# Four blocks of attention and mixture-of-experts on eight cores: five places where work changes its place in an engine's order

## The chip, the cores and the metric

The kernel runs on one Trainium2 chip, on all 8 of its cores. Each core takes two of the 16 sequences (256 tokens in all) through the whole network and shares nothing with the others, so the cores run the same program on different data. The metric is the device time in microseconds (us) of the slowest core. The engines of a core are TensorE (PE, with its weight loads as PEld), VectorE (DVE), ScalarE (ACT), GpSimd (POOL) and SyncE (SP, which here issues every transfer). They run their own streams of instructions in order and meet only at semaphores.

## The reference

Four pairs of an attention A0 to A3 and a feed-forward step F0 to F3, each on the layer-normed x and added to x:

```
x = x + attention_0(layernorm(x), ctx)         # 16 heads, then @ Wc.T + bc
x = x + moe_0(layernorm(x))                    # 8 experts of 176, top 2, softmax; shared 352
x = x + attention_1(layernorm(x), ctx)         # 32 heads of 8
x = x + moe_1(layernorm(x))                    # 32 experts of 128, top 8, grouped; shared 256
x = x + attention_2(layernorm(x), ctx)         # Wq, keys and values expanded from ctx, causal, Wout
x = x + ternary_ffn(layernorm(x))              # weights quantised in groups of 64, rms norm
x = x + attention_3(layernorm(x), ctx)
x = x + moe_3(layernorm(x))                    # 8 experts of 176, top 2, sigmoid; shared 352
```

The quantiser of the sixth line is elementwise except for one mean over 64 rows: `scale = clip(mean(|w|), 1e-8)`, `q = clip(round(w / scale), -1, 1)`, weight `q * scale`. All inputs are float32: x is 16 x 128 x 256, ctx 16 x 128 x 64.

## The kernel before

Tokens lie in two tiles (t = 0, 1) of 128, in X. A product that needs more than the fast matmul's precision is made of a high part (the value rounded by a cast) and a low part (the rest, by a subtraction): for streamed weights ACT casts WS to WH (L664) and POOL subtracts to WL (L543, two instructions to a block).

**The experts** (F0, F1, F3: 14, 34 and 14 blocks of 128 hidden columns; F2: 8). For block i, PE makes gate and up (L1475, L1477; L1472 in F2), ACT takes silu of the gate (L795), DVE multiplies (`mul`, L1123, into AV). In F0 and F3 blocks from 2 on are then weighed by their expert's share: the shares are turned and spread with SEL8, a matrix of ones and zeros (L1492), and DVE multiplies again (`weigh`, L1130). `down` multiplies AV with the down weights (L1518, in F1 L1516) and counts S.dn. PE's up product of block i waits for mul(i - 2), whose bank it writes; in F0 DVE puts the routing of the tokens (`route(2)`: L945 to L993, small chained operations of 16 columns) between mul(0) and mul(1).

In F1 each down product goes to a bank of its own and DVE adds it to X with the token's weight (`add`, L1155, two instructions); down(i) waits for add(i - 2), which frees its bank (S.y). DVE's order in step i is mul(i), then add(i - 3). The last two are added by L1201, tile by tile, and the next norm begins behind it.

In F2 ACT squares AV (L801) and casts it to AH (`hidden_high`, L803), DVE makes AL (`low`, L1136) and sums the squares (`gather`, L1141), PE makes down from both (L1501, L1502, the last three blocks L1542, L1543). The sum of squares goes through PE (L1525, L1528), DVE (L1214) and POOL (L647), and its root scales the result as it is added to X (L1226).

`last_downs` makes the last three down products of F0, F2 and F3 for tile 0 and then for tile 1 (L1549), so that tile 0 can be added (`finish`, L1229) while tile 1 is made. After F3, `out` is stored tile by tile.

**Attention** is written out by a list of events (`order`), which every engine walks in the same order and of which it does its own part. A unit n (0 to 3) is a sequence and half of its heads. T turns its queries (PE L1354; copy by ACT L733), F makes products for the maxima (PE L1367, reduced by DVE L1086), R turns the queries again with the maxima in them (PE L1354; copy L740), S makes scores (L1378 and L1380 in A2) and ACT's exp (L747), P the values (L1393), O turns the result back (L1428) and DVE divides it (L1098, L1101). T, R, O and the quantiser's Qs write two banks, B4 and B5, in turn: each waits until the one before the last has been read (`turned`).

**The quantiser** of F2's weights works in 12 chunks of 512 columns beside other work. Qa and Qg are ACT's absolute value and sign (L718, L721), Qs is PE's sum over 64 rows with GROUP (L1342) and DVE's scale from it (L1051). POOL makes a difference and a sum (L574, L577), and Qk is the rest on DVE (L1058, L1064, L1068). Chunks 10 and 11 lie in A2; `with_quant` spreads four places over the list from event `start` on: Qa, Qg of 10; Qs of 10 with Qa, Qg of 11; Qk of 10 with Qs of 11; Qk of 11.

**POOL's constants.** `group_ones` makes GROUP (L590, L593), `whose_units` makes WHOSE by four selections and SEL8 from it by one cast of 1792 columns (L553 to L561). Both stand between the splits of the sixth and seventh weight block, at the start of F0.

Of the kernel before, what the change touches and what calls it, by code (L numbers as in the profile page):

```python
# [22 lines left out]
NT = 2  # L23
# [87 lines left out]
def with_second_product(stages):  # L111
# [14 lines left out]
         "A1": with_others(with_quant(order(4), range(TQ_F0, TQ_F0 + TQ_A1), 4), [("H", i, 0) for i in F1_EARLY], 18, 12),  # L126
         "A2": with_quant(with_second_product(order(2)), range(BEFORE_A2, N_TQ), 0), "A3": with_others(order(4), [("H", i, 0) for i in F3_EARLY], 8, 12)}

# [116 lines left out]
def build(nc, x, ctx, lw, bias_c, bias_r, bias_g, wb, qw, out):  # L245
    stack = ExitStack()
    with stack:
# [109 lines left out]
        def tokens(t):  # L357
            return bass.ts(t, P)
# [94 lines left out]
        def _(pool):  # L453
# [156 lines left out]
            for t in range(NT):  # L610
                root(0, t)
            values("A0")
            for idx in range(SPLIT_IN_A0):
                split_low(idx)
# [11 lines left out]
            split_low(SPLIT_IN_A0)  # L626
            group_ones()
            split_low(SPLIT_IN_A0 + 1)
            whose_units()
            for idx in range(SPLIT_IN_WC, RING):  # L630
# [28 lines left out]
        def _(act):  # L659
# [130 lines left out]
            def experts(f):  # L790
# [6 lines left out]
                def hidden_high(i):  # L797
                    n = f.step + i
                    act.wait_ge(S.mul, n + 1)
                    ge(act, S.sg, i - 2)  # L800
                    nc.scalar.activation(SQ_SUM[:] if i == 0 else SQ[:, i % 2], AV[:, n % HELD], ACT.Square).then_inc(S.sq, 1)  # L801
                    ge(act, S.dn, n - 2)
                    nc.scalar.copy(AH[:, n % 3], AV[:, n % HELD]).then_inc(S.ah, 1)  # L803

# [62 lines left out]
        def _(dve):  # L867
# [249 lines left out]
            def experts(f, to_stats=None):  # L1117
# [14 lines left out]
                def low(i):  # L1132
                    n = f.step + i
                    dve.wait_ge(S.ah, i + 1)
                    ge(dve, S.dn, n - 2)
                    nc.vector.tensor_tensor(AL[:, n % 3], AV[:, n % HELD], AH[:, n % 3].bitcast(F32), ALU.subtract).then_inc(S.al, 1)  # L1136
# [31 lines left out]
                for i in range(f.n):  # L1168
                    late = [b for b in BETWEEN[i] if b < i] if weighed(f) else []
                    for b in late:  # L1170
                        weigh(b)
                    mul(i)
                    if weighed(f):
# [9 lines left out]
                    if f is F1:  # L1183
                        if i < 4:
                            route(i + 2)
                        if i >= LAG + 1:
                            add(i - LAG - 1)
# [78 lines left out]
        def _(pe):  # L1266
# [175 lines left out]
            def experts(name):  # L1442
# [88 lines left out]
                def last_downs():  # L1531

                    for t in range(NT):
                        for i in range(f.n - 1 - LAG, f.n):
# [156 lines left out]
```

## Time and profile before

| what | value |
| --- | --- |
| median of 3 runs (lowest, highest) | 317.06 us (316.56, 318.42) |
| the profiled execution: its own time | 315.59 us |
| the profiled execution: span of its slowest core (5) | 313.9 us (cores 313.1 to 313.9) |
| mean granted TensorE clock, every core | 0.995 |
| busy: PE, PEld | 294.1 (94%), 242.1 (77%) us |
| busy: DVE, ACT, POOL | 203.9 (65%), 158.9 (51%), 129.6 (41%) us |
| DMA, mean share of 16 engines; moved | q1: 36.4%; 29.76 MB |

The span runs from the first to the last instruction of a core; the execution's own time has 1.7 us around it, and is 1.47 us below the median of the runs. In the timeline a row is a run of like instructions: start, duration, engine, line, output<-input, shape, and in brackets how long the engine stood idle before and what ended that. A busy PE at 94% contains products that only keep its clock up (L1279), so its share alone does not say how much could be gained.

Stages lie at: A0 8 to 26, F0 32 to 71, A1 72 to 102, F1 107 to 190, A2 196 to 220, F2 227 to 240, A3 243 to 272, F3 276 to 311 us.

### The profile page before, as it was taken

Reading aid. Unit: us, or ns where it says so; the run is one execution under the profiler, and the core shown is the slowest. Engines: PE = TensorE matmul, PEld = TensorE weight load, DVE = VectorE, ACT = ScalarE, POOL = GpSimd, SP = SyncE. Lnnn points to the kernel's source line nnn. Section 1 sums busy time; section 2 is a strip of 40 time slices with the busy share of each in tenths; the row PEclk is TensorE's granted clock in tenths of the full one; section 3 lists DMA queues with packets and bytes.
Section 4 is the critical chain, followed back from the end, with each engine's and each line's share of the span. In section 5 each row is a group of like instructions: output and inputs, shape, how many; then the busy total and the mean of one; then the engine's idle time right before and its main releaser. Section 6 shows DMA issues by size and latency. Waiting matters only on the chain.

```text
span 313.9 us, 6213 instructions; the slowest of 8 cores (313.1 to 313.9 us)
## 1 busy us (share of the span) xinstructions
PE 294.1 (94%) x2102; PEld 242.1 (77%) x2102; DVE 203.9 (65%) x527; ACT 158.9 (51%) x338; POOL 129.6 (41%) x218
## 2 busy tenths in 40 slices
PE   6798989999999999999999998999999999999996
PEld 4656988886555799999999986777798555699994
DVE  4645765798943476989989876564576865444232
ACT  3694553762686534566664433566274477343410
POOL 5094985892130016877756562050102221003600
PEclk9999999999999899999999999999999999999999
DMA  6564362865031006677778883000000031003200
GB/s 149 186 142 146 103 158 67 219 180 133 0 102 33 1 19 163 177 200 198 191 173 212 200 205 82 2 2 0 0 3 1 2 100 36 0 5 99 69 0 33
DMA packets 21038, 29.76 MB, mean 95 GB/s; under 512 B 2832, under 2 KB 11408, under 8 KB 20880
## 3 DMA queue, kind: packets, MB, share of 16 engines
q1 hardware_dynamic: 21008, 29.37, 36.4%
q8 instruction: 17, 0.28, 0.4%
q14 instruction: 13, 0.11, 0.1%
HBM read 29.10 MB, written 0.26 MB: 94 GB/s over the span
## 4 chain that ended last, share of the span: by engine, by line
PE 78%; DVE 8%; ACT 6%; issue 5%; DMA 1%; POOL 1%; SPq 0%; DVEq 0%; ACTq 0%; POOLq 0%
PE B L1475 18%; PE B L1516 9%; PE B L1477 9%; PE B L1518 5%; PE B L1279 5%; PE B L1393 4%; PE B L1376 4%; PE B L1367 4%; PE B L1354 3%; PE B L1428 2%; PE B L1472 2%; DVE QX L1086 2%; PE B L1335 1%; DMA X<-x 1%; PE B L1492 1%
## 5 line engine op out<-in xcount | busy, mean ns | idle before, releaser
L543 POOL TENSOR_TENSOR WL<-WS,WH 128x256 fp32r<-128x256 f32 x124 | 89.1, 743 | 87.2 <-ACT WH L664 86.5
L1475 PE MATMUL B<-XT,WH 128*128 128x256 f32 x496 | 110.6, 303 | 1.3 <-DVE AV L1123 1.3
L1475 PEld LDWEIGHTS B<-XT,WH 128*128 128x128 f32 x496 | 82.8, 191 | 3.3 <-DVE AV L1123 1.5
L795 ACT ACTIVATE SIL<-B 128x256 f32<-128x256 f32 x70 | 27.0, 385 | 76.6 <-PE B L1475 73.1
L1477 PE MATMUL B<-XT,WL 128*128 128x256 f32 x248 | 65.2, 284 | 0.0
L1123 DVE TENSOR_TENSOR AV<-B,SIL 128x256 f32<-128x256 f32 x70 | 29.4, 422 | 34.6 <-PE B L1475 30.0
L1477 PEld LDWEIGHTS B<-XT,WL 128*128 128x128 f32 x248 | 47.6, 192 | 1.1
L1086 DVE TENSOR_REDUCE QX<-B 128x4 fp32r<-128x512 f32 x48 | 31.5, 688 | 15.1 <-PE B L1367 14.4
L664 ACT CAST WH<-WS 128x512 fp32r<-128x512 f32 x62 | 37.7, 617 | 0.0
L1516 PE MATMUL B<-WD,AV 128*128 128x256 f32 x136 | 34.9, 380 | 0.5 <-DVE X L1155 0.5
L747 ACT ACTIVATE EX<-B 128x512 f32<-128x512 f32 x48 | 29.0, 604 | 12.5 <-PE B L1376 8.3
L1279 PE MATMUL B<-KS_A,IDENTR 128*128 128x512 f32 (+1 forms) x124 | 34.6, 397 | 0.0
L479 POOL TENSOR_TENSOR RS<-VE,HALF 128x1 f32<-128x1 f32 x16 | 9.1, 570 | 51.7 <-DVE VE L883 51.7
L1155 DVE SCALAR_TENSOR_TENSOR X<-B,WGT,X 128x256 f32<-128x256 f32 x60 | 26.0, 474 | 0.1
L1516 PEld LDWEIGHTS B<-WD,AV 128*128 128x128 f32 x136 | 23.2, 189 | 3.0 <-DVE AV L1123 0.9
L1279 PEld LDWEIGHTS B<-KS_A,IDENTR 128*128 128x128 f32 x124 | 21.2, 189 | 4.3 <-issue 1.6
L1354 PE MATMUL B<-IDENT,QX 128*128 128x128 f32 x128 | 19.5, 276 | 3.7 <-ACT KS_A L676 1.9
L1518 PE MATMUL B<-WD,AV 128*128 128x256 f32 x88 | 21.9, 379 | 0.0
L1393 PE MATMUL B<-EX,VU_A 128*32 128x128 f32 x384 | 20.4, 285 | 0.7 <-ACT EX L747 0.7
L1354 PEld LDWEIGHTS B<-IDENT,QX 128*128 128x128 f32 x128 | 14.8, 140 | 7.6 <-ACT KS_A L676 2.4
L1376 PE MATMUL B<-QXT,KS_A 128*128 128x512 f32 x40 | 19.7, 492 | 1.0 <-ACT QXT L740 1.0
L1367 PE MATMUL B<-KS_A,QXT 128*128 128x512 f32 (+1 forms) x48 | 16.6, 398 | 1.6 <-ACT QXT L733 0.6
(191 smaller groups left out, 438.2 us busy)
## 6 DMA issues: line engine op xcount, KB each, us to landing
WS<-wb SPq DMA_DIRECT2D x62, 256.0 KB, 3.6
WD<-wb SPq DMA_DIRECT2D x62, 128.0 KB, 3.9
QA<-qw SPq DMA_DIRECT2D x12, 256.0 KB, 4.9
LW<-lw SPq DMA_DIRECT2D x1, 1072.0 KB, 9.8
X<-x SPq DMA_DIRECT2D x2, 128.0 KB, 3.1
out<-X SPq DMA_DIRECT2D x2, 128.0 KB, 2.0
BC<-bias_c SPq DMA_DIRECT2D x1, 128.0 KB, 9.5
CTX<-ctx SPq DMA_DIRECT2D x1, 64.0 KB, 2.2
```

Of the source, the lines that this page charges most:

```text
L543: last = nc.gpsimd.tensor_tensor(WL[:, idx % RING, cols], WS[:, idx % RAW, cols], WH[:, idx % RING, cols].bitcast(F32), ALU.subtract)
L664: nc.scalar.copy(WH[:, idx % RING], WS[:, idx % RAW]).then_inc(S.whi, 1)
L1086: nc.vector.tensor_reduce(maxima, of_step, AX, ALU.max).then_inc(S.mx, 1)
L1123: nc.vector.tensor_tensor(AV[:, n % HELD], B[2 + n % 2][:, 0:T], SIL[:, n % 3], ALU.mult).then_inc(S.mul, 1)
L1279: nc.tensor.matmul(bank[:, 0:of.shape[1]], by, of, start=True, stop=True)
L1354: last = nc.tensor.transpose(bank[:, tokens(j)], QX[:, n, tokens(j)].bitcast(F32), IDENT[:])
L1376: last = nc.tensor.matmul(B[2 + s % 2][:], KS1[a.keys][:, n, tokens(s)], QXT2[:, n % 2], start=True, stop=True)
L1393: last = nc.tensor.matmul(B[6 + n % 2][bass.ts(j, STRIP), tokens(s)], values_of, EX[:, (q0 + s) % 4, tokens(j)], start=True, stop=True, sk ...
L1475: last = nc.tensor.matmul(bank[:, 0:T], WH[:, k, at], x, start=first, stop=final)
L1477: nc.tensor.matmul(bank[:, 0:T], WL[:, k, at], x, start=False, stop=False)
L1516: last = nc.tensor.matmul(B[4 + n % 2][:, bass.ts(t, D)], hidden, WD[:, idx % RING], start=True, stop=True)
L1518: last = nc.tensor.matmul(B[6 + t][:, 0:D], hidden, WD[:, idx % RING], start=i == 0, stop=i == f.n - 1)
```

## The change

1. `whose_units` and `group_ones` are called in A0, ahead of the first split, behind a wait for DVE's second low part of the queries (S.qlo at 2), and no longer at F0's start.
2. In F1's last step DVE does add(30) ahead of mul(33) and not behind it.
3. In A2's list the places of chunks 10 and 11 are spread from event 8 on and not from event 0.
4. The high part of F2's last block is made by DVE, in front of its low part, and not by ACT. `low` asks for the down products first and for AH after that.
5. F3's last three down products go block by block, both tiles of one block together, and tile 0's signal comes with the last block.

```diff
-         "A2": with_quant(with_second_product(order(2)), range(BEFORE_A2, N_TQ), 0), "A3": ...
+         "A2": with_quant(with_second_product(order(2)), range(BEFORE_A2, N_TQ), 8), "A3": ...
...
             values("A0")
+            pool.wait_ge(S.qlo, 2)
+            whose_units()
+            group_ones()
             for idx in range(SPLIT_IN_A0):
                 split_low(idx)
...
             split_low(SPLIT_IN_A0)
-            group_ones()
             split_low(SPLIT_IN_A0 + 1)
-            whose_units()
             for idx in range(SPLIT_IN_WC, RING):
...
-                    ge(act, S.dn, n - 2)
-                    nc.scalar.copy(AH[:, n % 3], AV[:, n % HELD]).then_inc(S.ah, 1)
+                    if i < f.n - 1:
+                        ge(act, S.dn, n - 2)
+                        nc.scalar.copy(AH[:, n % 3], AV[:, n % HELD]).then_inc(S.ah, 1)
...
                 def low(i):
                     n = f.step + i
+                    ge(dve, S.dn, n - 2)
+                    if i == f.n - 1:
+                        dve.wait_ge(S.mul, n + 1)
+                        nc.vector.tensor_copy(AH[:, n % 3], AV[:, n % HELD]).then_inc(S.ah, 1)
                     dve.wait_ge(S.ah, i + 1)
-                    ge(dve, S.dn, n - 2)
...
+                    if f is F1 and i == f.n - 1:
+                        add(i - LAG - 1)
                     mul(i)
...
-                        if i >= LAG + 1:
+                        if LAG + 1 <= i < f.n - 1:
                             add(i - LAG - 1)
...
                 def last_downs():
 
+                    if f is F3:
+                        for i in range(f.n - 1 - LAG, f.n):
+                            idx = f.w + i
+                            pe.wait_ge(S.sw, routed_at(f, i) + 1)
+                            pe.wait_ge(DSEM[idx % RING], 16 * (idx // RING + 1))
+                            for t in range(NT):
+                                last = nc.tensor.matmul(B[6 + t][:, 0:D], AV[:, (f.step + i) % HELD, tokens(t)], WD[:, idx % RING],
+                                                        start=False, stop=i == f.n - 1)
+                                if t == 0 and i == f.n - 1:
+                                    last.then_inc(S.half, 1)
+                            last.then_inc(S.dn, 1)
+                        return
```

On **POOL** at F0's start, before, from the split of the sixth weight block on:

```order
L543 TENSOR_TENSOR WL<-WS,WH 128x256 [waits whi,group]
L543 TENSOR_TENSOR WL<-WS,WH 128x256
L553 MEMSET WHOSE 128x112
L556 MEMSET WHOSE 32x112 [waits const]
L557 AFFINE_SELECT WHOSE<-WHOSE 32x112 [waits const]
L559 AFFINE_SELECT WHOSE<-WHOSE 32x112 [waits const]
L556 MEMSET WHOSE 32x112 [waits const]
L557 AFFINE_SELECT WHOSE<-WHOSE 32x112 [waits const]
L559 AFFINE_SELECT WHOSE<-WHOSE 32x112 [waits const]
L561 CAST SEL8<-WHOSE 128x1792 [waits const]
L543 TENSOR_TENSOR WL<-WS,WH 128x256 [waits whi]
```

With the change they stand in A0, behind the copy of its values:

```order
L491 COPY VU_A0<-CTX 128x8x16
L553 MEMSET WHOSE 128x112 [waits qlo]
L556 MEMSET WHOSE 32x112 [waits const]
L557 AFFINE_SELECT WHOSE<-WHOSE 32x112 [waits const]
L559 AFFINE_SELECT WHOSE<-WHOSE 32x112 [waits const]
L556 MEMSET WHOSE 32x112 [waits const]
L557 AFFINE_SELECT WHOSE<-WHOSE 32x112 [waits const]
L559 AFFINE_SELECT WHOSE<-WHOSE 32x112 [waits const]
L561 CAST SEL8<-WHOSE 128x1792 [waits const]
L590 MEMSET GROUP 128x128
L593 MEMSET GROUP 64x64 [waits group] x2
L543 TENSOR_TENSOR WL<-WS,WH 128x256 [waits whi,group]
```

All eight instructions of WHOSE and SEL8 and the three of GROUP stand ahead of the first split now; at F0's start only splits are left.

On **DVE** in A2, from the second half of unit 1's maxima to the first result, before (QS from B5 is chunk 10's scale, QS from B4 chunk 11's):

```order
L1051 TENSOR_SCALAR QS<-B5 128x512 [waits q_k,q_sum]
L1086 TENSOR_REDUCE QX<-B0 128x4 [waits f]
L1086 TENSOR_REDUCE QX<-B1 128x4 [waits f]
L1058 TENSOR_TENSOR QM<-QD,QU 128x512 [waits q_out,q_d]
L1064 TENSOR_TENSOR QM<-QM,QS 128x512 [waits q_m,q_r]
L1068 TENSOR_TENSOR WQ<-QM,QG 128x512 [waits q_g,q_k]
L1051 TENSOR_SCALAR QS<-B4 128x512 [waits q_k,q_sum]
L1086 TENSOR_REDUCE QX<-B0 128x4 [waits f]
L1086 TENSOR_REDUCE QX<-B1 128x4 [waits f]
L1098 RECIPROCAL RD<-B5 128x8 [waits tb]
```

The same stretch with the change (lines are two higher):

```order
L1088 TENSOR_REDUCE QX<-B0 128x4 [waits f]
L1088 TENSOR_REDUCE QX<-B1 128x4 [waits f]
L1053 TENSOR_SCALAR QS<-B5 128x512 [waits q_k,q_sum]
L1088 TENSOR_REDUCE QX<-B0 128x4 [waits f]
L1088 TENSOR_REDUCE QX<-B1 128x4 [waits f]
L1060 TENSOR_TENSOR QM<-QD,QU 128x512 [waits q_out,q_d]
L1066 TENSOR_TENSOR QM<-QM,QS 128x512 [waits q_m,q_r]
L1070 TENSOR_TENSOR WQ<-QM,QG 128x512 [waits q_g,q_k]
L1053 TENSOR_SCALAR QS<-B4 128x512 [waits q_k,q_sum]
L1100 RECIPROCAL RD<-B5 128x8 [waits tb]
```

Chunk 10's scale stands behind unit 2's maxima now, and its three last operations and chunk 11's scale stand behind unit 3's maxima, where they stood ahead of them.

On **PE** a transpose of the queries with their maxima (R) whose bank was last written by a chunk waits for that chunk's scale (q_s). This is the piece with R of unit 3, behind the scores of unit 2, with the change:

```order
L1385 MATMUL B2<-MK,IDENTR 128x512 [waits ex,k2own,q2]
L1387 MATMUL B2<-QXT2,KS2 128x128 x4
L1361 MATMUL B4<-IDENT,QX 128x128 [waits q_s,mx]
L1361 MATMUL B4<-IDENT,QX 128x128 x3
L1400 MATMUL B7<-EX,VU_A2 32x128 [waits ex]
```

R of unit 3 writes B4, which chunk 11's sum holds until DVE has read it; this wait stood there before too. R of unit 1 waited for chunk 10's scale (q_s) before and waits for q2 now; R of unit 2 waited for q2 and waits for q_s now.

## Rows read from the trace of the kernel before

**Rows 1.** The page: the chain that ended last, its shares by engine
```profile
PE 78%; DVE 8%; ACT 6%; issue 5%; DMA 1%; POOL 1%; SPq 0%; DVEq 0%; ACTq 0%; POOLq 0%
```

**Rows 2.** Timeline, start of F0: start us, us, engine line op, idle before
```profile
34.79 0.20 POOL L553 MEMSET WHOSE<- 128x112 f32 x1
...
36.89 1.68 POOL L561 CAST SEL<-WHOSE 128x1792 fp32r<-128x1792 f32 x1
36.96 1.64 DVE L985 TENSOR_TENSOR R<-R,R 128x16 f32<-128x16 f32 x1
...
38.53 4.18 POOL L543 TENSOR_TENSOR WL<-WS,WH 128x256 fp32r<-128x256 f32 x6
...
38.63 0.66 DVE L992 CAST WTS<-R 128x16 fp32r<-128x16 f32 x1
...
39.90 0.74 DVE L1123 TENSOR_TENSOR AV<-B,SIL 128x256 f32<-128x256 f32 x2
...
40.36 0.39 PE L1475 MATMUL B<-XT,WH 128*128 128x256 f32 x1 [1.26 <-DVE AV L1123]
```

**Rows 3.** Line 985, F0's and F3's: ns min/median/max
```profile
L985 DVE TENSOR_TENSOR R<-R,R x2: 174/908/1641, 37.0 to 279.6; 128x16 f32<-128x16 f32 x2
```

**Rows 4.** Timeline, start of A0
```profile
7.34 0.33 POOL L491 COPY VU_A<-CTX 128x128 f32<-128x128 f32 x1
7.44 0.34 DVE L887 TENSOR_SCALAR XN<-X,MV,RS 128x128 f32<-128x128 f32 x1
...
8.07 0.29 DVE L1042 TENSOR_TENSOR QX<-XN,QX 128x128 fp32r<-128x128 f32 x1
...
12.16 0.29 DVE L1042 TENSOR_TENSOR QX<-XN,QX 128x128 fp32r<-128x128 f32 x1
...
15.65 5.67 POOL L543 TENSOR_TENSOR WL<-WS,WH 128x256 fp32r<-128x256 f32 x8 [7.98 <-ACT WH L664]
```

**Rows 5.** Timeline, end of F1
```profile
186.97 0.43 DVE L1123 TENSOR_TENSOR AV<-B,SIL 128x256 f32<-128x256 f32 x1 [1.08 <-PE B L1475]
...
187.31 1.85 DVE L1155 SCALAR_TENSOR_TENSOR X<-B,WGT,X 128x256 f32<-128x256 f32 x4
...
188.32 2.08 PE L1516 MATMUL B<-WD,AV 128*128 128x256 f32 x8 [0.52 <-DVE X L1155]
```

**Rows 6.** Timeline, A2
```profile
204.81 0.63 PE L1354 MATMUL B<-IDENT,QX 128*128 128x128 f32 x4 [0.61 <-DVE QS L1051]
...
207.72 0.42 DVE L1058 TENSOR_TENSOR QM<-QD,QU 128x512 bf16<-128x512 bf16 x1
...
209.41 0.69 DVE L1051 TENSOR_SCALAR QS<-B 128x512 bf16<-128x512 f32 x1
...
211.57 0.69 DVE L1086 TENSOR_REDUCE QX<-B 128x4 fp32r<-128x512 f32 x1 [0.88 <-PE B L1367]
...
212.73 0.63 PE L1354 MATMUL B<-IDENT,QX 128*128 128x128 f32 x4
```

**Rows 7.** Timeline, end of F2
```profile
237.97 0.42 DVE L1136 TENSOR_TENSOR AL<-AV,AH 128x256 fp32r<-128x256 f32 x1
...
239.02 0.36 PE L1542 MATMUL B<-WQ,AH 128*128 128x256 f32 x1
...
240.09 0.48 DVE L1226 SCALAR_TENSOR_TENSOR X<-B,RI,X 128x256 f32<-128x256 f32 x1 [0.67 <-POOL RI L647]
```

**Rows 8.** Timeline, end of F3
```profile
307.81 3.13 PE L1549 MATMUL B<-WD,AV 128*128 128x256 f32 x12
...
308.94 1.59 PEld L1549 LDWEIGHTS B<-WD,AV 128*128 128x128 f32 x8 [0.51 <-DVE AV L1130]
...
310.97 0.42 DVE L1229 TENSOR_TENSOR X<-B,X 128x256 f32<-128x256 f32 x1 [0.87 <-PE B L1549]
```

**Rows 9.** Windows: us, each engine's busy us (count), PEclk, DMA share, GB/s
```profile
37.50:40.90 3.40, 2.14 (x15) 1.83 (x14) 3.07 (x5) 1.42 (x3) 3.40 (x5) 1.00 0.09 30
106.80:110.20 3.40, 3.40 (x17) 3.40 (x18) 1.41 (x5) 1.89 (x3) 0.00 (x0) 0.50 0.02 5
```

More of the change, by code:

```diff
@@ L126 @@
          "A1": with_others(with_quant(order(4), range(TQ_F0, TQ_F0 + TQ_A1), 4), [("H", i, 0) for i in F1_EARLY], 18, 12),
-         "A2": with_quant(with_second_product(order(2)), range(BEFORE_A2, N_TQ), 0), "A3": with_others(order(4), [("H", i, 0) for i in F3_EARLY], 8, 12)}
+         "A2": with_quant(with_second_product(order(2)), range(BEFORE_A2, N_TQ), 8), "A3": with_others(order(4), [("H", i, 0) for i in F3_EARLY], 8, 12)}
 TURNED = {a: [e[:2] for e in ORDER[a] if e[0] in ("T", "R", "O", "Qs")] for a in ORDER}
```

## The prediction, made before the changed kernel was run

> **What bounds the kernel now.** I began with the chain of waits that ended last: 78% of it is TensorE's work, 8% VectorE's, 6% ScalarE's, 1% POOL's [rows 1]. So an edit is worth what it takes from a wait of TensorE, or from the short chains on VectorE between two stages. The change touches five places; I read the timeline at each and then the granted clock. Two of the places show a wait of TensorE that the edit is aimed at (1.26 us in F0, 0.52 us at the end of F1), one a wait of 0.61 us in A2, one of 0.51 us at the very end, and the last place, in F2, none. The sum is made against the profiled execution's own 315.59 us; the median of the runs shown is 1.47 us above it, and I carry differences over to it unchanged. About 0.5%, 1.6 us, is what a measurement of this kernel can tell from no change.
>
> **1. The selector matrix.** In F0 the cast that makes SEL8 ran on POOL from 36.89 for 1.68 us. A multiplication of 16 columns on VectorE, L985, was issued at 36.96 and took 1.64 us [rows 2]; the same instruction in F3, where no cast stands beside it, takes 0.174 us [rows 3]. The two small operations behind it took 0.66 us beside a POOL subtraction, the second like the first [rows 2]. So here a VectorE operation on SBUF operands waits until the POOL instruction that reads SBUF is over. All this is the routing between mul(0) and mul(1); mul(1) began at 39.90, and TensorE, which waits for it, stood idle 1.26 us [rows 2]. Without the cast, L985 is 1.47 us shorter. But the eight instructions from 34.79 on are gone from POOL too, so that the splits of blocks 6 and 7, which ran behind the cast, now run beside the routing. Each of its four operations with SBUF operands can lose what L992 loses today, 0.5 us (0.66 against the 0.17 of L985 alone). Today's loss is 1.47 + 0.5 + 0.5 = 2.45 us. I follow the queue: POOL's splits of 0.7 us each (4.18 us in six), free to start about 36.0 when ScalarE has cast block 6, meet L950 (0.35 lost), L985 (0.1), L992 and L993 (0.5 each), 1.4 us in all. Mul(1) comes 1.05 us earlier. **Gain 1.05 us**; at least 0.45 (four losses of 0.5), at most the whole wait, 1.26.
> What it costs where it goes: in A0 the wait is met when VectorE's second low part ends, 8.07 + 0.29 = 8.36 [rows 4]. WHOSE took 36.89 - 34.79 = 2.1 us [rows 2], so the cast runs from about 10.5 to 12.2, and GROUP behind it. POOL has nothing else until its first split at 15.65, before which it idled 7.98 us [rows 4]: that cover is 3 us longer than the work, and no split comes later. VectorE's next subtraction from two SBUF operands starts at 12.16 [rows 4], just as the cast ends. Its scaling of 128 columns ran 7.44 to 7.78 in its usual 0.34 us beside a POOL copy at 7.34 to 7.67 [rows 4], so I take it as unhindered: cost 0, and at most 0.6 us if it waits for the cast after all.
> The Trainium skill (SBUF — State Buffer, section "SBUF: two separate sides") says that the second pair of ports is an exclusive lock between the two engines, held for a whole instruction, and that VectorE needs it in a two-port mode or with two SBUF inputs. By that rule the trace agrees for L985; the scaling would have to wait too if it ran in a two-port mode, which is a rival below.
>
> **2. F1's last additions.** Mul(33) began at 186.97 after 1.08 us of idling, and behind it four additions ran to 189.16; TensorE waited 0.52 us for the first pair, and made the last two down products from 188.32 on [rows 5]. The last one needs the second pair. Add(30) needs down(30), which is long done, and its two instructions, 0.87 us, fit into the 1.08 us. Then add(31) does not wait for add(30) but only for down(31), done when TensorE began to wait (188.32 - 0.52 = 187.8), and ends at 188.7: 0.45 us earlier. TensorE's last product, VectorE's last additions and A2 all follow it. **Gain 0.45 us**, between 0.3 and the 0.52 of the wait. Behind mul(33) nothing is queued that TensorE wants earlier; if add(30) overran, mul(33) would slip by no more than 0.1.
>
> **3. The chunks in A2.** R of unit 1 at 204.81 waited 0.61 us for chunk 10's scale, which shared its bank [rows 6]. That wait goes. But F of unit 2 next to it needs ScalarE's copy, so I count 0.3 of it (bounds 0 and 0.61). In return VectorE has chunk 10's last operations and chunk 11's scale behind unit 3's maxima, as the order of VectorE shows. Today the three operations take from 207.72 to 209.41, 1.69 us, the scale 0.69, all done at 210.10; R of unit 3 starts at 212.73 without a wait [rows 6]. With the change they start when the last maxima end: 211.57 - 0.3 + 0.69 = 211.96; the scale runs from 213.65 to 214.34; R of unit 3, which writes that bank, comes at about 214.4 and not at 212.73. Nothing fills TensorE's queue in front of it: the values of unit 1, the rest of unit 2 and all of unit 3 stand behind it in order. The later waits are covered: the result of unit 1 on VectorE comes at about 218.5, and TensorE asks for it only behind unit 3. POOL's part of a chunk and ScalarE's two operations lie where both have idle time. **Loss 1.65 us**, between 1.35 (all 0.61 arrive) and 1.95 (none does). This is the largest term, and the one against the change.
>
> **4. F2's last high part.** VectorE began its last low part at 237.97; TensorE used it at 239.02 [rows 7]. A cast of 128 x 256 is not shown on VectorE; it costs at least nothing, and no more than the 0.42 us of the subtraction of that shape [rows 7]. At 0.42 the low part ends at 238.8, still ahead of 239.02. The chain to A3 goes through the sum of squares and POOL's root, for which VectorE waited until 240.09 [rows 7], and no step of that has moved; ScalarE's saved cast ends in idle time. **0**, at most 0.1 lost.
>
> **5. F3's end.** Twelve instructions of the last down products began at 307.81, and the weight load waited 0.51 us for the last weighing at 308.94 [rows 8]. Block by block, eight of them (1.75 us: 3.13 less 0.5 is 0.22 for each of twelve) lie ahead of the last block, which is ready then: no wait, and the last product ends 0.25 us earlier, with it the addition at 310.97 and the second store. The first tile's addition moves 0.6 us later, to just ahead of the second, and its store still goes out first. **Gain 0.25 us**, between 0 (the two stores, now 0.4 us apart, hinder each other) and 0.3.
>
> **Sum**: -1.05 - 0.45 + 1.65 + 0 - 0.25 = -0.10 us: 315.5 against the profiled 315.59, 317.0 for the median. The bounds of the terms give -1.0 to +1.5 with all of them at one end; about 316.2 to 318.2 for this case alone.
>
> **The rivals.**
> *The wait in A2 does not arise* (VectorE is done with chunk 11 in time, or others fill in). For it: TensorE does not wait there today [rows 6]. Against it: the order of both engines. Then 3 brings 0.3 and the sum is -2.05: 315.0.
> *F1's slow stretch goes.* From 106.80 to 110.20 the granted clock was 0.50, 1.2 and not 2.4 GHz, and TensorE was busy throughout [rows 9]: some 1.7 us lost. What preceded it were small products with waits, and 1 and 2 move everything in time. If an earlier start of F1 escapes it on all cores: 317.0 - 1.7 = 315.3. Against it: every core has it (one such stretch in 313.9 us is the mean clock of 0.995 that each shows), and a shift of 1 us changes little of what lies ahead.
> *The clock falls in A2*, the case on the slow side: at R of unit 3 TensorE now stands idle 1.65 us. If the clock is granted at half for as long as in F1, and TensorE is bound by it, that costs up to 1.7 us more: 318.7. It decides if this wait is more than the clock bears here; the 1.26 us in F0 it bore, at 1.00 with TensorE busy 2.14 of 3.40 us [rows 9], and this one is 0.4 us longer. The Trainium skill (TensorE: Matmul & The Clock Gate, Part 4) says that transposes do not count as TensorE being busy as other products do; by that A2, half made of them, is the more exposed.
> *The cast stands in VectorE's way in A0*: the scaling of unit 2's queries, just ahead of 12.16, waits for it, 0.6 us at most: 317.6.
>
> **How the numbers follow.** My forecast 0.66; no wait in A2 0.08; F1's slow stretch gone 0.08; clock falling in A2 0.10; cast in the way 0.08. The first two rivals are faster by over 0.5%, the third is slower, the rest within. With the tails of my own case that is faster 0.15, same 0.75, slower 0.10. The predicted time is 317.0; the range reaches to the fast rivals at 315.3 and nearly to the slow one, 318.6.
>
> **What would show it.** In the profile after: (1) L985's successor in F0 at 0.2 to 0.7 us and TensorE's wait for mul(1) at 0.2 us or gone, the first split in A0 not later than 15.7 us; (2) no wait for X ahead of the last two down products of F1; (3) no wait for the scale at R of unit 1, and one of 1.5 to 1.9 us at R of unit 3; (4) the sum of squares' chain unchanged, the wait of TensorE for AL at most 0.1; (5) twelve down products in one piece. I am wrong if the wait in (3) is under 1 us, if the granted clock differs from before in any stretch of A2 or F1, or if F0 gains under 0.5 us.

## The result, and the profile after

The changed kernel took **318.44 us** (median of 20 runs, 317.83 to 338.08), the kernel before 316.84 us beside it (20 runs, 315.69 to 350.16). The ratio is 1.0058, 95% interval 1.0045 to 1.0072: slower by 0.58%. (On some executions of every kernel one die is disturbed and the time some per cent longer; the ratios and the counts below leave these out, and as runs 5 to 8 had hardly any others, no verdict is drawn from their times and only their stages at full clock are read.) I had forecast no difference (-0.10 us); by the ratio it is 1.8 us. The time lies in the range I gave, the sign was wrong.

Spans and granted clocks of the profiled run:

```profile
core 0: 315.7 us, clock 0.984
core 1: 315.8 us, clock 0.983
core 2: 314.7 us, clock 0.988
core 3: 315.4 us, clock 0.984
core 4: 316.7 us, clock 0.978
core 5: 314.6 us, clock 0.989
core 6: 314.5 us, clock 0.989
core 7: 316.0 us, clock 0.983
```

Before, all eight cores had 0.995 and 313.1 to 313.9 us. This is the view to read first: not one core has the clock on which my sum was made, and there are three different ones. A stretch of 3.4 us at half clock takes 3.4 / 2 / 315 = 0.0054 from a core's mean, so 0.995 is one such stretch, 0.989 two, 0.984 three, 0.978 four. Core 0, A2, on TensorE (line numbers of this kernel: L1361 is the transposing of queries, T and R):

```profile
208.89 0.56 PE L1387 MATMUL B<-QXT,KS 128*128 128x128 f32 x4
210.93 0.63 PE L1361 MATMUL B<-IDENT,QX 128*128 128x128 f32 x4 [1.48 <-DVE QS L1053]
...
212.19 0.94 PE L1387 MATMUL B<-QXT,KS 128*128 128x128 f32 x4
```

The new wait of 1.48 us at R of unit 3 is there, ended by chunk 11's scale. Just behind it the same four products of L1387 take 0.94 us where they took 0.56. The windows of core 0 say why (columns as in [rows 9]):

```profile
103.00:106.40 3.40, 2.85 (x24) 2.59 (x24) 1.46 (x4) 1.75 (x5) 0.11 (x1) 1.00 0.01 2
106.40:109.80 3.40, 3.40 (x30) 3.40 (x30) 2.33 (x16) 1.76 (x4) 0.00 (x0) 1.00 0.02 5
206.00:213.00 7.00, 5.52 (x51) 4.04 (x49) 4.27 (x9) 2.78 (x6) 3.22 (x3) 0.94 0.01 2
213.00:217.00 4.00, 4.00 (x28) 2.87 (x27) 1.53 (x4) 1.57 (x3) 0.48 (x1) 0.50 0.00 0
217.00:222.00 5.00, 5.00 (x29) 3.33 (x29) 1.00 (x4) 2.62 (x5) 0.00 (x0) 0.50 0.00 0
```

TensorE stood idle 1.48 of the 7 us from 206, and from 212.2 to 222.4 its clock was granted at 0.50 (1.2 instead of 2.4 GHz). The half-clock stretch that F1 had before [rows 9] is gone on this core: 1.00 from 106.40 on. On core 5 it was the other way round, with the same wait of 1.48 us:

```profile
105.40:108.80 3.40, 3.40 (x20) 3.40 (x20) 2.03 (x9) 1.89 (x3) 0.00 (x0) 0.59 0.02 5
209.00:216.00 7.00, 5.52 (x60) 3.90 (x59) 4.54 (x10) 2.92 (x6) 2.55 (x2) 1.00 0.00 0
216.00:222.00 6.00, 5.82 (x43) 4.16 (x43) 2.15 (x9) 3.56 (x8) 0.00 (x0) 1.00 0.00 0
276.40:279.80 3.40, 3.40 (x19) 3.40 (x18) 2.27 (x16) 1.77 (x3) 0.00 (x0) 0.54 0.02 5
```

F1's stretch stayed, A2 kept its full clock, and a new half-clock stretch came at F3's start. Cores 0, 1, 3, 4 and 7 have the 10.2 us in A2 and none in F1 (core 4 also one of 3.4 us in F0); cores 2 and 6 look like core 5.

To see the edits apart from the clock I took the starts of the statistics that open each stage (BATCH_NORM_STATS2), core by core, against the same core before. What each stretch added, in us:

| | up to F0 | F0 | F1 | A2 | from A2's end on | core's whole span |
|---|---|---|---|---|---|---|
| core 0 (clock falls in A2) | +0.11 | -1.11 | -1.96 | +5.44 | -0.35 | +2.14 |
| core 5 (clock falls at F3) | -0.43 | -1.05 | -0.42 | +1.61 | +1.01 | +0.69 |
| forecast | 0 | -1.05 | -0.45 | +1.65 | -0.25 | -0.10 |

(What lies ahead of F0 differs by up to 0.8 us, to either side, from core to core in every kernel; A1 adds under 0.05.)

Core 5 is the forecast, term by term, to within 0.05 us until the clock falls at F3's start. Core 0 shows what the clock makes of it: 1.96 - 0.45 = 1.5 us from F1's stretch that went, and 5.44 - 1.6 = 3.8 us from A2's that came.

The other places. VectorE in F0, core 0, beside POOL's splits:

```profile
36.89 0.26 DVE L987 TENSOR_TENSOR R<-R,R 128x16 f32<-128x16 f32 x1
37.18 0.65 DVE L994 CAST WTS<-R 128x16 fp32r<-128x16 f32 x1
37.86 0.67 DVE L995 TENSOR_TENSOR WTS<-R,WTS 128x16 fp32r<-128x16 f32 x1
38.45 0.74 DVE L1125 TENSOR_TENSOR AV<-B,SIL 128x256 f32<-128x256 f32 x2
```

L987 took 1.64 us before [rows 2] and takes 0.26 us. The two behind it lose 0.5 us each beside POOL's subtractions, as I had counted, and mul(1) starts right behind them. TensorE's wait for it is 0.24 us where it was 1.26 us [rows 2]:

```profile
38.92 0.39 PE L1482 MATMUL B<-XT,WH 128*128 128x256 f32 x1 [0.24 <-DVE AV L1125]
```

A0 on core 4, VectorE's scaling:

```profile
11.31 0.89 DVE L889 TENSOR_SCALAR XN<-X,MV,RS 128x128 f32<-128x128 f32 x1
```

and POOL's cast and first split:

```profile
10.29 1.68 POOL L561 CAST SEL<-WHOSE 128x1792 fp32r<-128x1792 f32 x1
...
15.54 2.15 POOL L543 TENSOR_TENSOR WL<-WS,WH 128x256 fp32r<-128x256 f32 x3 [2.95 <-ACT WH L665]
```

The cast ran to 10.29 + 1.68 = 11.97. The scaling, issued at 11.31, took 0.89 us, to 12.20, where such a scaling takes 0.34 us [rows 4]: it was held until the cast was over. Nothing came of it: on this core F0 began within 0.1 us of its time. The split begins at 15.54 here; on the same core before it was 15.40, and on the others with the change it comes between 15.2 and 15.4. The end of F1 on core 0, and the end of F3:

```profile
185.90 1.10 PE L1523 MATMUL B<-WD,AV 128*128 128x256 f32 x4 [0.20 <-DVE X L1160]
...
309.92 2.75 PE L1546 MATMUL B<-WD,AV 128*128 128x256 f32 x12
```

The wait ahead of the last down products of F1 is 0.20 us where it was 0.52 [rows 5], and the twelve of F3 run in one piece in 2.75 us where they took 3.13 with a wait inside [rows 8]. In F2 the high part now on VectorE took 0.29 us (core 5, a cast from 237.73, the subtraction from 238.05), and the high product that uses it began at 238.78, within 0.1 us of its old place in the stage [rows 7].

### The profile page after: what moved, and what is told of

Its sections match the earlier page's. It is cut to its first block, busy times and chain, and to the rows that moved or that the text cites. A ratio compares the mean times of both kernels' runs of the same rounds, so it can differ in the third digit from the quotient of the medians.

```text
span 316.7 us, 6213 instructions; the slowest of 8 cores (314.5 to 316.7 us)
## 1 busy us (share of the span) xinstructions
PE 298.8 (94%) x2102; PEld 245.8 (78%) x2102; DVE 202.0 (64%) x528; ACT 158.7 (50%) x337; POOL 130.1 (41%) x218
## 4 chain that ended last, share of the span: by engine, by line
PE 78%; DVE 8%; ACT 6%; issue 5%; DMA 1%; POOL 1%; SPq 0%; DVEq 0%; ACTq 0%; POOLq 0%
PE B L1482 18%; PE B L1523 9%; PE B L1484 9%; PE B L1286 6%; PE B L1525 5%; PE B L1400 4%; PE B L1383 4%; PE B L1374 4%; PE B L1361 3%; PE B L1435 2%; PE B L1479 2%; DVE QX L1088 2%; PE B L1342 1%; DMA X<-x 1%; PE B L1307 1%
## 5 line engine op out<-in xcount | busy, mean ns | idle before, releaser
L1286 PE MATMUL B<-KS_A,IDENTR 128*128 128x512 f32 (+1 forms) x124 | 35.7, 407 | 0.0
L1361 PE MATMUL B<-IDENT,QX 128*128 128x128 f32 x128 | 19.4, 276 | 3.7 <-DVE QS L1053 1.5
L1400 PE MATMUL B<-EX,VU_A 128*32 128x128 f32 x384 | 21.2, 294 | 0.7 <-ACT EX L748 0.7
L1361 PEld LDWEIGHTS B<-IDENT,QX 128*128 128x128 f32 x128 | 14.8, 140 | 7.6 <-issue 2.9
```

Source lines behind the costliest of these rows:

```text
L1286: nc.tensor.matmul(bank[:, 0:of.shape[1]], by, of, start=True, stop=True)
L1361: last = nc.tensor.transpose(bank[:, tokens(j)], QX[:, n, tokens(j)].bitcast(F32), IDENT[:])
L1400: last = nc.tensor.matmul(B[6 + n % 2][bass.ts(j, STRIP), tokens(s)], values_of, EX[:, (q0 + s) % 4, tokens(j)], start=True, stop=True, sk ...
```

## The experiments

Theory: the late chunks cost the 1.6 us wait, and that idle time makes the clock fall in A2, 3.8 us more on the cores where it does, less the 1.5 us of F1's stretch; the other edits give back 1.75 us. Rival: what moves the clock is the shift of the stages by edits 1 and 2, and the chunks add their 1.6 us only.

Every run lists the span and the mean clock of each core, so one launch gives eight pairs. I sorted these pairs by the number of half-clock stretches, (1 - clock) x span x 2 / 3.4, rounded; a stretch of 10.2 us counts as three. Cores with three or more (half of those of the changed kernel, 4 of 152 of the first row) are left out of the three columns of spans. The span of cores without any tells what the order of work is worth, the mean number what the clock does with it. Number of runs in brackets, times in us:

| kernel | half-clock stretches per core | span with none | with one | with two | mean core | slowest core, mean |
|---|---|---|---|---|---|---|
| before, beside 1 to 4 (19) | 1.41 | 312.19 | 313.25 | 314.52 | 313.83 | 315.85 |
| changed (18, not beside them) | 2.61 | - | 313.28 | 314.73 | 315.28 | 316.88 |
| 1 chunks at their old place (7) | 1.12 | 310.24 | 311.85 | 313.02 | 312.02 | 313.96 |
| 2 late chunks alone (4) | 3.25 | - | 315.25 | 316.75 | 317.85 | 319.92 |
| 3 scale first (7) | 2.29 | 311.62 | 312.87 | 314.69 | 314.78 | 316.97 |
| 4 filled wait (11) | 1.30 | 312.09 | 313.30 | 314.95 | 313.89 | 315.56 |
| before, beside 9 to 12 (21) | 1.31 | 312.36 | 313.37 | 314.49 | 313.76 | 315.54 |
| 9 edits 4 and 5 (11) | 1.50 | 312.06 | 313.18 | 314.12 | 313.65 | 315.21 |
| 10 as 1, again (12) | 1.11 | 310.28 | 311.83 | 313.32 | 311.97 | 313.53 |
| 11 filled turns (4) | 0.25 | 310.57 | 311.12 | - | 310.71 | 311.80 |
| 12 F0 filled too (4) | 0.44 | 310.51 | 311.56 | - | 310.97 | 311.90 |

The first two rows hold the answer in short: at the same number of stretches the changed kernel is within 0.2 us of the one before (313.28 against 313.25 with one, 314.73 against 314.52 with two), near the -0.10 us of the sum, and it has 1.2 stretches more on the mean core. The first column also says that the kernel before has no fixed stretch: over 19 executions its cores have none, one, two or four, and the profile before, in which every core has F1's and no other, is one case of these.

**1. The chunks at their old place**, the rest of the change kept:

```
-         "A2": with_quant(with_second_product(order(2)), range(BEFORE_A2, N_TQ), 8),
+         "A2": with_quant(with_second_product(order(2)), range(BEFORE_A2, N_TQ), 0),
```

> The changed kernel with A2's chunks at their old place, all other edits kept. Theory (the late chunks cost 1.6 us at R of unit 3, and the clock falls in A2 because of that wait; the other edits give back about 1.75 us): faster than before by 1.4 to 1.9 us, ratio 0.994 to 0.9955, no half-clock stretch in A2 on any core, F1's stretch of 3.4 us kept on most cores. Rival (the shift by the selector matrix and by F1's last additions moves the stages against the clock, and the chunks have no part in it): stretches of half clock in A2 or at F3's start are still there on several cores, and the ratio is 1.000 or more.

Ratio 0.9921 (0.9866 to 0.9975), a little more than the theory had; the span without half-clock stretches is 1.95 us shorter than before. No core has a half-clock stretch in A2, so the shift of the other edits does not bring the clock down there. F1's stretch stayed on three cores only, not on most; F0's start has one on five. Three have one at F3's start, which the rival had named; but run 9, which has neither late chunks nor edits 1 and 2, has it on two, so it does not belong to the shift. The number of stretches fell a little (1.41 to 1.12), it did not rise.

**2. The late chunks alone**, the same line with 8, in the kernel before:

> The kernel before with A2's chunks eight events later and nothing else. Theory: slower than before by 1.6 us where the clock does not fall, and by 1.6 + 3.8 - 1.5 = 3.9 us where A2 falls to half clock for 10 us and F1's stretch goes, so a ratio between 1.005 and 1.013, with the wait of 1.5 to 1.6 us at R of unit 3 on all eight cores. Rival (the clock falls in A2 only with the shift of the other edits): 1.6 us on every core, ratio 1.005, clock traces as before.

Ratio 1.0114 (1.0057 to 1.0170), from four runs. R of unit 3 waits 1.48 us on all eight cores. The stage A2 is 1.6 us longer on cores 0, 1 and 4, which keep their clock there, and 5.43 to 5.55 us longer on cores 2, 3, 5, 6 and 7, which do not. F1's stretch is not tied to this: cores 2 and 7 have it as well as A2's, cores 1 and 4 have neither. Core 3, in windows around the wait:

```profile
211.00:214.00 3.00, 1.52 (x19) 1.15 (x17) 2.36 (x6) 0.70 (x2) 0.83 (x1) 1.00 0.00 0
214.20:224.30 10.10, 10.10 (x62) 7.21 (x60) 2.81 (x9) 4.58 (x9) 1.51 (x2) 0.50 0.00 0
```

TensorE is idle for half of the 3 us around R, then busy without a gap at half clock for 10 us. This edit alone brings both the wait and the half-clock stretch; the other four are not needed for either.

**3. The scale first.** In each event of the chunks VectorE takes the newer chunk's scale ahead of the older one's three operations:

```
-                res += [(q, chunks[j - late], 0) for q, late in (("Qk", 2), ("Qs", 1), ("Qa", 0), ("Qg", 0))
+                res += [(q, chunks[j - late], 0) for q, late in (("Qs", 1), ("Qk", 2), ("Qa", 0), ("Qg", 0))
```

> The changed kernel in which, at each event of the chunks, VectorE takes the scale of the newer chunk ahead of the last three operations of the older one. Theory (PE at R of unit 3 waits for the bank that chunk 11's scale frees, and that stands behind 1.6 us of chunk 10's work): the wait of 1.5 us is gone or under 0.3 us, A2 takes what it took before, no half clock in A2, and the kernel is 1.4 to 1.9 us faster than before (ratio 0.994 to 0.9955). Rival (the late place itself costs, by chunk 11's rest or by VectorE's total work): a wait of over 1 us turns up at another instruction of A2 and the ratio stays over 1.000.

The theory missed, and the rival's sign came: the wait at R is gone, and there is one nearly as long a little later. TensorE, core 2, and VectorE in the same stretch:

```profile
209.78 0.63 PE L1361 MATMUL B<-IDENT,QX 128*128 128x128 f32 x4
...
213.32 0.44 PE L1435 MATMUL B<-IDENT,OT 128*128 128x128 f32 x2 [1.38 <-DVE AO L1103]
```

```profile
208.95 0.68 DVE L1053 TENSOR_SCALAR QS<-B 128x512 bf16<-128x512 f32 x1
209.55 0.41 DVE L1060 TENSOR_TENSOR QM<-QD,QU 128x512 bf16<-128x512 bf16 x1
210.07 1.19 DVE L1066 TENSOR_TENSOR QM<-QM,QS 128x512 bf16<-128x512 bf16 x1
211.29 1.53 DVE L1070 TENSOR_TENSOR WQ<-QM,QG 128x512 fp32r<-128x512 bf16 x1
212.75 0.20 DVE L1100 RECIPROCAL RD<-B 128x8 f32<-128x8 f32 x1
212.97 0.29 DVE L1103 TENSOR_TENSOR AO<-B,RD 128x128 f32<-128x128 f32 x1
```

Unit 0's copy-out (L1100, L1103) frees the bank into which unit 1's result is turned, and it stands behind chunk 10's operations. These now run beside POOL's two operations for chunk 11, which the earlier scale released, and take 3.1 us instead of 1.5. A2 is 1.46 and 1.48 us longer than before on cores 5 and 2, and on the six other cores the clock fell there, for 6.8 us on five and 10.2 us on one. Ratio 1.0032 (1.0000 to 1.0064). The rival's reason was another, chunk 11's rest or VectorE's total; run 5 tells them apart.

**4. The wait filled.** The changed kernel, with work of no use in it:

```
                     elif stage == "R":
+                        if a.name == "A2" and n == 3:
+                            keep_clock(6, B[6], IDENTR[:], KS1["A1"][:, 0])
                         pe.wait_ge(S.mx, a.step + (n + 1) * a.ng)
```

> The changed kernel with six more 512-column matmuls of no use ahead of R of unit 3, 0.24 us each at full clock, so 1.45 us that cover the wait of 1.48 us without shortening it. Theory (the wait makes the clock fall): R of unit 3 starts at the same time, and the half clock of 10 us in A2 is gone on cores 0, 1, 3, 4 and 7, so 3.8 us less than the changed kernel on those, and F1's stretch of 3.4 us is either back (1.5 us) or not; ratio to before 0.999 to 1.001. Rival (the clock falls in A2 for what comes after the wait, the light stretch of A2's last two units): half clock in A2 as in the changed kernel, ratio 1.005 to 1.006.

Core 0:

```profile
209.38 1.61 PE L1286 MATMUL B<-KS_A,IDENTR 128*128 128x512 f32 x6
211.02 0.63 PE L1361 MATMUL B<-IDENT,QX 128*128 128x128 f32 x4
```

```profile
206.00:213.00 7.00, 6.97 (x66) 4.88 (x64) 4.27 (x9) 3.01 (x7) 3.18 (x4) 1.00 0.01 2
213.00:217.00 4.00, 4.00 (x49) 2.77 (x42) 2.03 (x6) 2.36 (x6) 0.59 (x1) 1.00 0.00 0
```

R starts at 211.02, as late as in the changed kernel (210.93); A2 is 1.59 to 1.65 us longer than before on every core; and no core has a half-clock stretch in it. The ratio is 1.0010 (0.9984 to 1.0037), the stretches per core 1.30, the spans 312.09, 313.30 and 314.95 us with none, one and two, against 312.19, 313.25 and 314.52 before. That the first pair differs by just the -0.10 us of my sum is luck, as the other two do not. A2's work behind R is the same as in the changed kernel, so that work alone does not let the clock fall: TensorE's idle time at R is needed for it.

**5. Chunk 10 behind unit 0's copy-out**, with the scale first as in 3:

```
+ORDER["A2"].remove(("Qk", 10, 0))
+ORDER["A2"].insert(ORDER["A2"].index(("O", 0, 0)) + 1, ("Qk", 10, 0))
```

> The late chunks once more, with the newer chunk's scale first and chunk 10's last three operations moved behind the copy-out of unit 0 on VectorE. The run with the scale first had shown the wait at O of unit 1 instead (1.38 us, ended by unit 0's copy-out, which stood behind chunk 10's operations). Theory now (the cost of the late chunks is where chunk 10's operations stand in VectorE's row, ahead of something that PE's next bank needs, and not that they are late): neither R of unit 3 nor O of unit 1 waits over 0.3 us, A2 takes within 0.3 us what it took before, no half clock in A2, and the ratio to before is that of the changed kernel with the chunks at their old place, 0.992 to 0.996. Rival (VectorE's total in A2's second half is too much wherever it stands): a wait of 1 us or more at R of unit 3, or at O of a later unit, and a ratio of 1.000 or more.

Core 5, TensorE through R and the values behind it, and VectorE:

```profile
211.51 0.56 PE L1390 MATMUL B<-QXT,KS 128*128 128x128 f32 x4
211.96 0.63 PE L1364 MATMUL B<-IDENT,QX 128*128 128x128 f32 x4
212.51 0.43 PE L1403 MATMUL B<-EX,VU_A 128*32 128x128 f32 x8
```

```profile
211.13 0.68 DVE L1056 TENSOR_SCALAR QS<-B 128x512 bf16<-128x512 f32 x1
211.73 0.20 DVE L1103 RECIPROCAL RD<-B 128x8 f32<-128x8 f32 x1
211.96 0.29 DVE L1106 TENSOR_TENSOR AO<-B,RD 128x128 f32<-128x128 f32 x1
212.16 1.16 DVE L1063 TENSOR_TENSOR QM<-QD,QU 128x512 bf16<-128x512 bf16 x1
```

No wait at R or at O, and no half clock in A2 on any core. A2 took 0.04 to 0.07 us more than before on cores 4 to 7, though the chunks are as late as in the change. Its cost is thus the place of three operations in VectorE's row, not their lateness.

**6. The selector matrix alone**, the calls of whose_units() and group_ones() moved as in the change:

> The kernel before with the selector matrix and the chunks' ones made in A0, and nothing else. Theory (the parts add up, and the clock has its own count of slow stretches): F0's milestones come 1.05 us earlier on cores without a slow stretch ahead of them, the spans of cores with the same number of slow stretches fall by 0.9 to 1.2 us, ratio about 0.9965. Rival (a shift of 1 us alone moves stages into A2's slow stretch): half clock in A2 on some core.

F0 is 1.03 to 1.11 us shorter on the six cores without a half-clock stretch at its start; the two with one gain 0.06 and 0.12. No half-clock stretch in A2.

**7. F1's last additions alone**, the add ahead of mul as in the change:

> The kernel before with the last additions of F1 placed ahead of its last product, and nothing else. Theory: the spans of cores with the same number of slow stretches fall by 0.3 to 0.6 us, ratio about 0.9985, which the five rounds may not tell from none; the wait of PE's transposes for the query stage at F1's end is as it was, and F1 ends 0.45 us earlier. Rival (the addition now holds the last product): less than 0.2 us, with a wait of PE's last downs for the product.

TensorE's down products at the end run without the wait [rows 5], twelve in one piece on core 5:

```profile
188.68 3.60 PE L1518 MATMUL B<-WD,AV 128*128 128x256 f32 x12
```

Their 0.30 us each, and the F1 of all cores here, are those of a clock granted at 0.81 for stretches of 4.7 to 15.1 us, of which I tell below; they hide a gain of 0.45 us, so this run decides nothing. The gain stands on the length of F1 in the others. On cores with one half-clock stretch of 3.4 us in it, as before, F1 is 0.42 to 0.47 us shorter in the changed kernel and in runs 1, 3, 4 and 10, which have this edit, and 0.00 to 0.04 us shorter in runs 2 and 9, which do not.

**9. Edits 4 and 5 alone** (F2's high part, F3's last downs):

> The kernel before with F2's last high part on VectorE and F3's last downs block by block, and nothing else. Theory: the stage of F2 as before within 0.1 us and the end 0.25 us earlier, so spans of cores with the same number of slow stretches fall by 0.1 to 0.4 us and the ratio is 0.998 to 1.001. Rival (F3's new order of the last downs gains nothing, since finish waits for both tiles anyway): 0.0 us.

Ratio 0.9986 (0.9963 to 1.0009). Spans 0.30, 0.19 and 0.37 us shorter with no, one and two stretches; the ratio's interval holds 1. The stage itself is sharper: from F3's first statistics to the end of the last addition before took 46.20 us on every core (46.19 to 46.21), and the cores of this run without a stretch there take 45.82, which is 0.38 us less. So the rival (no gain) does not fit. What follows, the second store, lasts 2.2 to 2.7 us from case to case, with the edit and without.

**8, 10, 11 and 12. Filling the turns.** Run 1 beats both kernels and still has 1.1 half-clock stretches per core, some of them at the turns of F1 and F3, where the normed x is transposed at the start of the stage and TensorE waits for the second tile. Runs 8 and 11 are one kernel, run 1's with this:

```
                 for t in tiles:
+                    if t and name in FIRST_TILE_EARLY:
+                        keep_clock(2, B[1], IDENTR[:], KS1["A1"][:, 0])
                     res = router_bank(name)[:, bass.ts(t, n)]
```

> The changed kernel with the chunks at their old place, and two more 512-column matmuls of no use in the 0.55 us in which PE waits for the second tile at F1's and at F3's turn. Theory (the slow stretches at 105 to 109 us and 274 to 280 us come from PE's light work at those two turns): the stretches there are gone or rarer, the mean number of slow stretches per core falls from 1.1 to under 0.8, the span of a core without any is the same as without the matmuls within 0.2 us, and the median is 0.5 to 1.5 us under that of the same kernel without them. Rival (they come from the router's narrow matmuls, 0.11 us each, which the fill doesn't change): same count within 0.2, same time.

> The changed kernel with A2's chunks at their old place once more, beside the two kernels with more matmuls of no use, on one chip. Theory: faster than before by 1.7 to 2.3 us in the spans of cores with the same number of slow stretches, ratio 0.992 to 0.995, and 1.0 to 1.5 slow stretches of 3.4 us per core, at F0's start, F1's turn and F3's turn.

> The chunks at their old place, and two more 512-column matmuls of no use ahead of the second tile's router products at F1's and F3's turn. Where this kernel was run first, every core of one die had other stretches, at 0.81 of full clock in F1, so its count could not be told from its neighbour's. Theory: no stretch of half clock at 105 to 109 us or at 274 to 283 us on any core, some at F0's start, so 0.2 to 0.7 slow stretches per core, and 0.5 to 1.5 us under the kernel without them in the median. Rival: same count and same time.

In run 8 none of the eight cores had a half-clock stretch at F1's or F3's turn, where runs 5, 6 and 7, on the same chip, had 4, 6 and 7 of them. Run 10 repeated run 1 (median 314.87 us, ratio 0.9934, 0.9901 to 0.9967). Beside it run 11 took 313.73 us, before 317.18 us, ratio **0.9876** (0.9840 to 0.9912), which is faster than before by 1.2%. Core 0 of run 10 and core 1 of run 11 from F1's turn on:

```profile
102.00:105.40 3.40, 2.85 (x18) 1.83 (x16) 1.77 (x6) 1.66 (x5) 0.55 (x1) 1.00 0.03 7
105.40:108.80 3.40, 3.40 (x18) 3.40 (x18) 1.18 (x4) 1.89 (x3) 0.00 (x0) 0.50 0.00 0
```

```profile
102.00:105.40 3.40, 3.40 (x19) 2.12 (x18) 1.84 (x6) 1.67 (x5) 0.55 (x1) 1.00 0.03 7
105.40:108.80 3.40, 3.40 (x30) 3.40 (x30) 1.87 (x9) 2.28 (x4) 0.00 (x0) 1.00 0.00 0
```

The 0.55 us of idling in the first window is filled, and the second is at full clock. The count fell from 1.11 to 0.25 per core. Cores without a stretch are 0.3 us longer (310.57 against 310.28), a little more than the 0.2 I allowed in run 8; that the matmuls cost this is not shown, as F1 without a stretch is no longer with them (2.0 us shorter than before, against 1.94 to 1.96 in run 10). The slowest core gains 313.53 - 311.80 = 1.7 us.

> As the last, and two more 256-column matmuls of no use between the two parts of the second tile's router products in F0, 0.12 us each, on PE's path. Theory (F0's stretch at 33 us comes from the light work of its turn as well): F0 0.25 us longer, no stretch of half clock on any core outside the last 3 us, and 0 to 1 us less in the median than without them, since the slowest of eight cores sets the time. Rival: the stretch at 33 us stays as often as it was, and the kernel is 0.25 us slower.

The rival won: four of eight cores have F0's stretch (one in run 11's profile), F0 is 0.2 us longer as expected, and the median was 314.25 us, 0.5 us over run 11's, which four runs each do not separate. Whether the added work was too little or at the wrong point is not shown.

## Why the prediction was wrong, point by point

**1, the selector matrix**: right. -1.05 forecast, -1.03 to -1.11 measured alone and in the change, by the mechanism named. In A0 the rival's step happened (the cast held the scaling by 0.55 us) and cost nothing, since what it fed was not waited for; I had priced it at up to 0.6. On a core whose F0 falls to half clock the gain is nearly lost (core 4: -0.06).

**2, the additions**: right. -0.45 forecast, -0.42 to -0.47 by the length of F1 in four kernels with the edit. Alone not resolved.

**3, the chunks**: the wait's place was right, and the stage is 1.60 to 1.66 us longer, against 1.65. The wait itself, 1.48 us, lies just under the 1.5 to 1.9 that I had asked for.

**4 and 5**: 0 and -0.25 forecast; together -0.19 to -0.37 in the spans of run 9. F3's end gave 0.38 us, in run 9 as in the change, more than my upper bound of 0.3, so this term was sized too small.

The bounds of the five terms add up to -0.7 to +1.3 us (+1.9 with the cast in the way), and not to -1.0 to +1.5 as I wrote; the forecast does not hang on it.

**What failed is the clock.** I carried the one half-clock stretch per core over unchanged, from a single profile, and gave a fall in A2 a chance of 0.10, because a wait of 1.26 us in F0 had left the clock alone [rows 9]. The runs show that the same 1.48 us in A2 brings it down on five cores of eight, alone (run 2) as in the change, and not at all when filled (run 4). Its size was wrong as well: I took F1's 3.4 us stretch and 1.7 us; here it was 10.2 us and 3.8 us. In the profile of the change F1's stretch is gone on just those cores (-1.5 us), which leaves 2.3 us, and on the other cores one at F3's start takes 1.5 us (47.33 us from F3's statistics to the last addition on core 5, 45.83 on core 0). The second rival, F1's half-clock stretch gone, thus came together with the third on five cores, and not instead of it. But F1's is also missing on cores 0, 4, 5 and 7 of run 9, where nothing ahead of F2's last block was changed: it comes and goes by itself, and what the change adds is A2's. And since the slowest of eight cores sets the time, a fall that takes some of the cores in each execution counts in nearly all of them; a chance per core is not a chance for the kernel.

The prediction set the wait against one in another stage by its length. F0's stands among expert products of 256 columns, A2's mostly among transposes and products of 128 columns; that this decides is not shown. The Trainium skill (TensorE: Matmul & The Clock Gate, Part 4) says that a transpose does not count as TensorE being busy in the way that other products do; I had named it and given it little weight. The runs fit it, but don't test it: run 4 filled the gap with plain products and replaced no transpose. "Half made of them" was also a misreading: of the 190 products between 196 and 220 us in the trace before (core 5), 43 are transposes (32 at L1354, 8 at L1428, 3 at L1300).

What stays open: why, of eight cores with one program and stages alike to about 0.1 us, some take the half-clock stretch in A2 and others do not. That those which took it had lost F1's is no rule, as in run 2 (cores 2 and 7) and run 3 (cores 3 and 7) some have both. Open too is the length of the stretch: 10.2 us behind one wait, mostly 6.8 in run 3, mostly 3.4 at the turns.

## What to carry to other kernels

Price an idle gap of TensorE at its length only if the granted clock behind it is sure to stay; in this attention stage of small products a gap of 1.5 us cost 1.6 us on some cores and 5.4 us on others. One profile shows one case of the clock: the kernel before had from none to four half-clock stretches on a core. Sort the cores of all runs by their mean clock before comparing two kernels: that took the order of work (0.2 us or less) and the clock (+1.2 stretches per core) apart, which the medians mix. When background work is moved, look at what stands behind it in its engine's row at the new place; moving three operations of the same late chunk behind one copy-out, with the newer scale first, left 0.04 to 0.07 us of its 1.6 us.

## What the runs showed of the hardware that I had not expected

- Plain matmuls of no use, put only where TensorE was idle, took half-clock stretches away: with six of 0.24 us in A2 no core had the 10.2 us at half clock that five of eight had without them, and two each at F1's and F3's turn brought 1.11 stretches per core to 0.25.
- On one chip the granted clock was 0.81, neither full nor half, for stretches of up to 15.1 us in F1, while TensorE was busy without a gap; all eight cores had such stretches in runs 5 to 8. Core 0 of run 5:

```profile
116.00:131.00 15.00, 15.00 (x90) 13.81 (x90) 10.96 (x24) 7.42 (x16) 9.31 (x16) 0.81 0.57 153
```

- VectorE's operations on two bf16 operands in SBUF are stretched by POOL's as the 32-bit ones are: L1066 took 1.19 us beside POOL's L574, which ran for 1.27 us, against 0.43 us alone (run 3).
